# Sending the first heads' row maxima in the fourth step of a batch, in an attention and expert kernel

## The edit

The turn of the first eight heads' maxima (`max_turn(1, 0)`) and its copy (`max_copy(1, 0)`) go from step 4 to step 3, ahead of the exponential step there. The vector engine does the three split operations together in step 2, ahead of `values(0)`, where they were spread over steps 2 and 3. The turn waits for the reading of the first values alone, and the second values wait for the copy of the turned maxima.

```diff
 # ScalarE
                 for s in range(NS):
                     if s == 1 and on[0]:
                         max_copy(0, 1)
+                    if s == 3 and on[1]:
+                        max_copy(1, 0)
                     if on[0]:
                         step(s)
...
-                    if s == 4 and on[1]:
-                        max_copy(1, 0)
 # vector engine
                     if s == 2:
                         if on[1]:
-                            row_max_step(1, 0, 0)
+                            for i in range(3):
+                                row_max_step(1, 0, i)
                         if on[2]:
                             values(0)
-                        if on[1]:
-                            row_max_step(1, 0, 1)
                         if on[-1]:
                             out_step(0, 0)
                     if s == 3:
                         if on[1]:
-                            row_max_step(1, 0, 2)
                             near_differences(0)
 # tensor engine: values
                     if t == 0 and on[0]:
                         pe.wait_ge(mT_cp, b * 2 + 2)
+                    if t == 1 and on[1]:
+                        pe.wait_ge(mT_cp, b * 2 + 3)
 # tensor engine: max_turn
                     if half == 0 and on[2]:
-                        pe.wait_ge(tok_ev, (b + 2) * 2 + 2)
+                        pe.wait_ge(tok_ev, (b + 2) * 2 + 1)
 # tensor engine: steps
+                    if s == 3 and on[1]:
+                        max_turn(1, 0)
                     if on[0]:
                         exp_step(s)
...
-                    if s == 4 and on[1]:
-                        max_turn(1, 0)
```

## The program it belongs to

```python
scores = (q @ k.T + rel_k_term) / sqrt(8)             # per batch and head, 256 x 256
attn = softmax(where(causal, scores, -1e9))
s = (attn @ v + rel_v_term) @ W_o + b_o
g = silu(sum_over_top2_experts(relu(xn @ w1 + b1) @ w2 + b2))
out = x + s * g
```

## Baseline

| | |
|---|---|
| median of 3 runs | 993.73 us (991.23 to 994.89) |
| profiled execution, own time | 998.57 us |
| its span in the profile | 996.8 us |
| mean granted clock of the tensor engine | 0.957 of full |
| PE busy | 821.5 us, 82% |
| DVE busy | 660.9 us, 66% |
| ACT busy | 501.5 us, 50% |
| POOL busy | 554.5 us, 56% |

### One profiled run, no edit

How to read it: one execution, slowest core, us unless ns; L and a number is a source line. 1 busy time by engine, 2 the same in 40 slices (tenths; PEclk the granted TensorE clock), 3 DMA queues, 4 the chain that set the end, 5 groups by cost and what they waited for, 6 DMA issues and landing times. The chain is left out here.

```text
span 996.8 us, 21235 instructions
## 1 busy us (share of the span) xinstructions
PE 821.5 (82%) x7612; PEld 662.4 (66%) x7612; DVE 660.9 (66%) x1404; ACT 501.5 (50%) x917; POOL 554.5 (56%) x834
## 2 busy tenths in 40 slices
PE   2761468999999999999899988787999999999920
PEld 2760346666767676666666756555999999999910
DVE  6448366788878787878786877653555555555538
ACT  1120336777777777777777767462333333333322
POOL 0600426777777777677776776561555555555520
PEclk9999979999999999999999999997999999999965
DMA  9940275676766667676767667747422222222159
GB/s 225 179 98 0 59 133 135 142 167 152 168 156 155 165 150 171 140 172 143 170 141 171 139 153 164 174 133 210 139 70 75 73 67 75 72 69 74 51 222 301
DMA packets 190535, 135.90 MB, mean 136 GB/s; under 512 B 69976, under 2 KB 169720, under 8 KB 190432
## 3 DMA queue, kind: packets, MB, share of 16 engines
q1 hardware_dynamic: 127200, 86.63, 34.9%
q10 hardware_dynamic: 52480, 25.89, 11.6%
q0 software_dynamic: 10752, 22.03, 8.1%
HBM read 81.06 MB, written 52.24 MB: 134 GB/s over the span
## 5 line engine op out<-in xcount | busy, mean ns | idle before, releaser
L976 DVE TENSOR_REDUCE far_top<-ps_max 128x4 f32<-128x1024 f32 (+1 forms) x192 | 234.5, 1221 | 87.7 <-PE ps_max L1139 79.1
L813 ACT ACTIVATE probs<-ps_exp 128x1024 f32<-128x1024 f32 x192 | 196.7, 1025 | 150.4 <-PE ps_exp L1159 121.2
L1371 POOL DMA_INDIRECT outputs_dram<-y_sb,slots x142 | 148.7, 1047 | 133.7 <-DVE y_sb L1466 108.6
L785 POOL DMA_INDIRECT slots_dram<-stage,stage_pos x128 | 125.8, 983 | 61.2 <-issue 54.1
L1407 PEld LDWEIGHTS ps_y<-w_cur,hT 128*128 128x128 f32 x1136 | 137.8, 192 | 3.6
L1407 PE MATMUL ps_y<-w_cur,hT 128*128 128x128 f32 x1136 | 138.1, 275 | 0.0
L1395 PE MATMUL ps_h<-xT,w_cur 128*128 128x256 f32 x568 | 135.7, 382 | 0.0
L1395 PEld LDWEIGHTS ps_h<-xT,w_cur 128*128 128x128 f32 x568 | 103.3, 192 | 11.8 <-ACT xT L1422 0.4
L1429 ACT ACTIVATE hT<-ps_h,w_cur 128x256 f32<-128x256 f32 x142 | 59.6, 471 | 97.9 <-PE ps_h L1395 97.9
L1159 PE MATMUL ps_exp<-q_st,k_st 116*128 116x256 bf16 x512 | 80.2, 280 | 29.3 <-DMA q_st<-max_T 28.6
L749 POOL TENSOR_TENSOR pv_near<-near_v,p_near 128x144 f32<-128x144 f32 x192 | 77.5, 436 | 40.6 <-ACT p_near L886 40.2
(11 more groups left out here) (156 smaller groups left out, 1448.3 us busy)
## 6 DMA issues: line engine op xcount, KB each, us to landing
parts_dram<-parts ACTq DMA_DIRECT2D x64, 384.0 KB, 6.6
q_st<-parts_dram SPq DMA_DIRECT2D x64, 192.0 KB, 3.8
k_st<-parts_dram SPq DMA_DIRECT2D x64, 192.0 KB, 6.8
slots<-slots_dram SPq DMA_DIRECT2D x71, 129.0 KB, 2.2
stage<-xn_dram SPq DMA_DIRECT2D x64, 128.0 KB, 2.5
q_st<-parts_dram SPq DMA_DIRECT2D x64, 96.0 KB, 6.2
k_st<-parts_dram SPq DMA_DIRECT2D x64, 96.0 KB, 6.3
xn_dram<-xn_chunk SPq DMA_DIRECT2D x16, 256.0 KB, 6.4
```

The costliest lines, as they stand in the source:

```text
L785: nc.gpsimd.indirect_dma_start(xd, bass.IndirectOffsetOnAxis(ap=stage_pos[:, t, s:s + 1], axis=0), stage[:, s, t, :], None).then_inc(scatt ...
L813: nc.scalar.activation(probs[s][:], ps_exp[:], ACT.Exp, scale=RS).then_inc(exp_done, 1)
L976: nc.vector.tensor_reduce(far_top[:, t, w * g:w * g + w], ps_max[:].rearrange("p (h k) -> p h k", h=w), AX.X, ALU.max).then_inc(max_rd, 1)
L1371: nc.gpsimd.indirect_dma_start(yd, bass.IndirectOffsetOnAxis(ap=slots[u][:, t, E:].bitcast(U32), axis=0), y_sb[u][:, t, :], None).then_inc ...
```

## On the chip

The edit saved 1.0% of the run time.

The changed kernel took 982.47 us (980.07 to 987.14, four runs) against 993.55 us for the kernel before: ratio 0.9897, 95% interval 0.9853 to 0.9940. Its profiled execution took 983.95 us; first, the head of its page.

A forecast was written before the change was run, and what follows sets the result against it. The tensor engine, nearly gapless at about 16.4 us per batch, was taken as the bound; 0.84 + 0.2 - 0.6 gave about 0.4 us over some 30 batches, 982 us from 993.7. Predicted: 983 us, from 973 to 997.

The forecast's parts named there:

- The first exponential product no longer waits for its maxima: Attention stage, tensor engine: the wait for the first heads' sent maxima vanishes, worth 0.84 us per batch.
- The queue reaches the last heads' loads sooner: Sending queue: next operand loads start about a microsecond sooner, saving half of 10.4 us of waits, 0.2 us per batch.
- About 0.6 us is given back in the fourth step: Fourth step: the turn waits some 0.4 us for the vector engine, and its own 0.2 us delays later work.
- The forecast's own two times, 417.57 and 417.85 us: Fourth step: tensor engine had issued its fourth maximum product by 417.57; the vector engine's first value evacuation ends near 417.85.
- The lag of the vector engine up to the next batch's first product: Batch end: the turn's 0.2 us delays the vector engine, whose last reduction releases the next batch with no slack.
- The strongest way to the other side: Where the gap was 0.70 us, a 0.9 us lag lengthens batches by 0.2 us, to 1000 us; slower overall 0.17.
- The sum, 0.84 + 0.2 - 0.6: Attention stage: about 0.4 us gained per batch, over some 30 batches near 12 us: 982 us from 993.7.

## Review

### Why the prediction was right, and where a step of it was not

The main cause of the gain is that the maxima of the first heads are sent about 3 us earlier in the batch. With turn and copy left in the fourth step but the send held to its old moment the kernel took 996.6 us, and with the early send 982.5 us. The order of the vector engine's operations is not the cause: that order alone, on the kernel before, took 1001.1 us, 0.9% longer than before.

The forecast was 983 us, from 973 to 997, and 982.5 us was measured. Point by point:

- *The first exponential product no longer waits for its maxima* (0.84 us in a batch). It held: 21.8 us of waits in 450 us went to none.
- *The queue reaches the last heads' loads sooner, worth 0.2 us.* They were issued 1.1 us sooner, in 2.3 us and not in 5.0, and the waits for them fell from 10.4 to 1.8 us, over some 27 batches 0.3 us each. It is not only the place behind the sends that made them slow: they were slow where they were issued just behind ScalarE's second store of the parts, and with the early start they mostly come ahead of it. A later start of these loads by itself costs little, though: with the early send kept and the loads begun about where they began before, waits of 9.1 us for them came back and the kernel took 984.7 us, because the turn behind them waited 5 us less.
- *About 0.6 us is given back in the fourth step: the turn waits some 0.4 us for the vector engine, and its own 0.2 us delays what follows.* The wait is real: 14.5 us in 450 us, 0.54 us on average in each of 27 batches. (The forecast's own two times, 417.57 and 417.85 us, are 0.28 us apart; the 0.15 us from the evacuation's end to the turn makes up the rest.) The lag of the vector engine up to the next batch's first product, which was to be part of the price, did not show as a gap. What it all costs was set too high: with the turn moved but the send held back the kernel took 0.4% longer than before, some 4 us, and not the 18 us that 0.6 us in 30 batches make. Most of its batches were 0.6 us longer than a quiet one of the kernel before (16.2 us or less), but half of the batches before were longer than that.
- *The strongest way to the other side, a vector engine that lags by 0.9 us because of a slow row maximum.* This came about in every second batch. Of 25 waits of the turn, 12 took 0.32 to 0.34 us, behind a row maximum of 0.70 to 0.73 us, and 10 took 0.84 to 0.89 us, behind one of 0.92 to 0.93 us. The batches with the long wait took 16.2 us and the others 15.7, and still the kernel was faster.
- *The sum, 0.84 + 0.2 - 0.6, each term at its full length.* Here a step failed: the forecast took the removed wait as time gained, term by term. With that wait taken away and nothing to pay for it, the sends going to rows that no product reads, the kernel before took 990.9 us, 0.5% less, where 968 to 978 was expected; with the sends left out as well it took 995.1 us, no gain at all. The tensor engine then ran some batches in 15.0 us and lost the time in others, at the loads or behind a vector operation that GpSimd held up for some 3 us. With the sends left out, the 11 batches with such an operation, of the stretch from 200 to 640 us, are the 11 that took 17.3 to 18.9 us.

That the sum came within a microsecond is luck in part. It set 31 us for the gain (0.84 and 0.2 us in 30 batches) and 18 us for the price; with the turn in its new place, the early send brought 14 us (996.6 to 982.5) and the price was 4 us. Both were too high, and the errors cancel in the difference.

What the change did is to make the batches regular. Before, half of them took more than 16.2 us; after, they alternate between 15.7 and 16.2 us, about what the quiet ones took before as well. On average a batch fell from 16.6 to 16.2 us. From the first projection to the last the two traces show 506.2 and 492.6 us, 13.6 us less; their spans differ by 14.7 us, the timed medians by 11.1.

Why the early send pays in the new order, when removing the wait in the old order does not, is shown only in part. That the turn's new wait keeps the vector engine's product out of GpSimd's longest runs fits the traces: the product was held up for 3 us in 11 batches without sends and in one of the changed kernel, where it mostly starts 1.2 to 1.5 us into that run and not 0.5 to 0.8. The kernel before, with its wait for the maxima in place, had only two. This was not tried by itself and stays an argument.

### What to carry to other kernels

In a pipeline where several engines are busy most of the time, a wait in the trace is not the price of its cause: 21.8 us of waits removed brought less than 5 us here. Take such a wait away by itself first (send to a spare place, or send nothing) and see which wait takes over. Look also at what else the new moment of a transfer moves: here a small send put into an idle stretch of the queue let the large loads start ahead of another queue's stores. An operation put earlier on a loaded engine has to be paid for at once (0.4 and 0.9% in the two kernels that had only that), so it pays only if what it enables moves as well.

### What the hardware showed beyond that

The vector engine's product of two operands in SBUF took 0.48 us alone and, in the kernel without the sends, 3.30 us when it began 0.48 us into a run of GpSimd's operations. In the changed kernel a product that began 1.48 us into such a run took 0.79 us:

```profile
423.27 0.79 DVE L950 SCALAR_TENSOR_TENSOR prod<-qk,rel_col 128x256 f32<-128x256 f32 x1
```

with GpSimd at

```profile
421.79 2.56 POOL L749 TENSOR_TENSOR pv_near<-near_v,p_near 128x144 f32<-128x144 f32 x6
```

The Trainium skill, "SBUF — State Buffer", section "SBUF: two separate sides", says that the two engines share a pair of ports under an exclusive lock, that whichever starts first holds it for its whole instruction, and that a vector operation with two inputs in SBUF is among those that take part, against a GpSimd operation that reads SBUF. The traces agree that the product waits, by 2.8 us in the first case; they differ in the length there, since it was held over the rest of six operations of about 0.4 us and most of the 1.11 us operation behind them, not over one instruction. In the second case it ended 0.29 us before the six operations did, with 0.3 us lost.

The loads' issue time goes with ScalarE's stores. The first `k_st` load of the last heads (192 KB) took 1.4 to 3.1 us to issue when it came 0.7 to 1.2 us behind the second store of 384 KB, in 25 batches of the kernel before, and 0.6 to 0.9 us ahead of that store, in 21 of the changed kernel. With the loads held 4.2 us later, and so 4.4 to 5.3 us behind the store, it took 0.6 to 1.1 us in 24 batches.

Some of the stalls also cost clock. Without the sends, seven of the eleven batches with a stalled product took 17.3 us at the full granted clock. The four of 18.6 to 18.9 us are those in which the granted clock fell, to 0.91 on average; of one of them the last row shows the part behind the tensor engine's waits of 1.78 us and 0.33 us, at 0.50, the lower of the clock's two levels (1.2 and 2.4 GHz). What sets the four apart is not shown. The columns are stretch and its length, busy time and count of PE, PEld, DVE, ACT, POOL, then clock, DMA share, GB/s:

```profile
263.40:280.70 17.30, 15.21 (x178) 11.25 (x174) 15.21 (x28) 12.26 (x22) 14.02 (x24) 1.00 0.64 153
395.60:414.40 18.80, 16.69 (x178) 12.27 (x174) 15.35 (x28) 12.14 (x22) 14.10 (x24) 0.91 0.59 144
406.00:409.00 3.00, 3.00 (x27) 2.17 (x27) 1.81 (x5) 0.96 (x3) 2.13 (x6) 0.50 0.43 55
```

The six value products that begin at 405.92 us took 1.50 us, and 0.83 us in the next batch.
